# Scan stage: five of GpSimd's 27 products with B go back to VectorE

### What does this kernel compute?

```python
def step(h, inp):                      # for each of 1024 positions
    dt_t, B_t, C_t, x_t = inp
    h = jnp.exp(dt_t[:, :, None] * A) * h + (dt_t * x_t)[:, :, None] * B_t[:, None, :]
    y_t = jnp.einsum('ben,bn->be', h, C_t)
    return (h, y_t)
...
out_fwd, out_rev = (out2[:Bb], out2[Bb:, ::-1])
out = (out_fwd + out_rev) * 0.5 + x_flat
```

### Which lines change?

Units 22, 38, 51, 65 and 147 leave the list: B of these units is spread by TensorE and multiplied by VectorE, and their DMA, GpSimd product and ScalarE copy go. Tiles counted from zero are k // 16, so four of them lie in tiles 1 to 4 and the last in tile 9. The ring of two buffers of `b_rep` is filled in the order of the list, so later units use the other buffer where an odd number of units before them has left.

```diff
-POOL_UNITS = (4, 18, 22, 36, 38, 46, 51, 53, 65, 68, 80, 83, 97, 99, 113, 117, 126, 130, 136, 147, 153, 163, 165, 177,
+POOL_UNITS = (4, 18, 36, 46, 53, 68, 80, 83, 97, 99, 113, 117, 126, 130, 136, 153, 163, 165, 177,
               181, 185, 189)
```

### Where does the old version spend its time?

The page is one execution under the profiler, slowest core; times in us unless marked ns, Lnnn a source line. Parts: engine busy times, 40 slices in busy tenths (PEclk is TensorE's granted clock), DMA queues, the critical chain, the costliest instruction groups (busy, mean ns, idle before and its releaser), DMA issues. The chain is left out here.

```text
span 1129.6 us, 9635 instructions
## 1 busy us (share of the span) xinstructions
PE 1032.7 (91%) x3278; PEld 370.6 (33%) x3278; DVE 921.2 (82%) x616; ACT 566.8 (50%) x602; POOL 919.4 (81%) x369
## 2 busy tenths in 40 slices
PE   7899998989999999999997987989999999999468
PEld 2233233333333333333332323334333333333122
DVE  1399898979999989999999899930396979989883
ACT  5766849798866666766667644320201112011212
POOL 0179999999998989999999998710298989989990
PEclk9879999999999999999999899999999999999779
DMA  3233556644556453656454756358695988946202
GB/s 89 97 135 134 201 161 172 198 160 145 192 163 182 148 174 133 178 159 221 151 191 149 186 151 213 120 120 156 128 154 95 155 150 118 168 94 98 45 1 79
DMA packets 112769, 162.78 MB, mean 144 GB/s; under 512 B 63962, under 2 KB 76992, under 8 KB 112720
## 3 DMA queue, kind: packets, MB, share of 16 engines
q1 hardware_dynamic: 109264, 155.17, 52.7%
q10 hardware_dynamic: 3456, 6.99, 2.2%
HBM read 137.43 MB, written 11.23 MB: 132 GB/s over the span
## 5 line engine op out<-in xcount | busy, mean ns | idle before, releaser
L754 POOL TENSOR_TENSOR hc<-h,c_rep 128x1024 f32<-128x1024 f32 x191 | 447.1, 2359 | 32.4 <-DVE h L807 30.0
L807 DVE TENSOR_TENSOR_SCAN h<-a,bu 128x1024 f32<-128x1024 f32 x192 | 436.6, 2283 | 24.2 <-ACT bu L635 7.2
L452 PE MATMUL y_ps<-hc,ident 128*128 128x512 f32 x768 | 374.9, 612 | 17.1 <-POOL hc L754 16.7
L625 ACT ACTIVATE a<-dt,a_neg 128x1024 f32<-128x1024 f32 x192 | 216.0, 1143 | 146.3 <-DVE h L807 116.8
L452 PEld LDWEIGHTS y_ps<-hc,ident 128*128 128x128 f32 x768 | 141.7, 192 | 218.6 <-issue 168.9
L794 DVE TENSOR_TENSOR bu<-bu,u 128x1024 f32<-128x1024 f32 x165 | 199.6, 1209 | 14.7 <-PE bu L422 12.9
L1261 POOL TENSOR_TENSOR prod_p<-vw,at 128x3584 f32<-128x3584 f32 x18 | 130.4, 7242 | 83.0 <-ACT at L1220 81.8
L1135 PE MATMUL sc_ps<-x,w_up 128*64 128x480 f32 (+3 forms) x672 | 141.1, 570 | 1.4 <-DMA x<-qk 1.4
L1135 PE MATMUL sc_ps<-x,w_low 96*64 96x480 f32 (+6 forms) x672 | 136.6, 556 | 0.0
L1208 ACT ACTIVATE sc<-sc_ps,rel 128x512 f32<-128x512 f32 x24 | 16.5, 687 | 232.8 <-PE sc_ps L1135 232.8
L422 PE MATMUL bu<-st,pick 96*128 96x512 bf16 (+1 forms) x438 | 102.7, 394 | 26.9 <-DVE h L807 23.8
(11 more groups left out here) (137 smaller groups left out, 985.1 us busy)
## 6 DMA issues: line engine op xcount, KB each, us to landing
c_rep<-bc_d SPq DMA_DIRECT2D x128, 512.0 KB, 3.8
c_rep<-bc_d SPq DMA_DIRECT2D x128, 256.0 KB, 4.0
vw<-v_d SPq DMA_DIRECT2D x24, 532.0 KB, 9.3
x<-qk SPq DMA_DIRECT2D x66, 140.0 KB, 4.5
b_rep<-bc_d SPq DMA_DIRECT2D x17, 512.0 KB, 5.0
b_rep<-bc_d SPq DMA_DIRECT2D x20, 256.0 KB, 5.1
scores_d<-sc ACTq DMA_DIRECT2D x48, 98.0 KB
at<-scores_d SPq DMA_DIRECT2D x48, 98.0 KB, 4.6
```

The lines of the kernel that those rows point to most:

```text
L452: mm = pe.matmul(y_ps[:, cols(th)], ident[:, :], hc[:, k % HC_RING, cols(th)], start=(n == 0 and d == 0), stop=(n == N_ST - 1))
L625: nc.scalar.activation(a[:, k % A_RING, :], dt[:, tile % 2, :], ACT.Exp, scale=a_neg[:, kind_of(tile), n:n + 1]).then_inc(exp_done, 1)
L754: nc.gpsimd.tensor_tensor(hc[:, k % HC_RING, :], h[:, k % H_RING, :], c_rep[:, k % C_RING, :], ALU.mult).then_inc(hc_done, 1)
L807: nc.vector.tensor_tensor_scan(scan_order(h[:, k % H_RING, :], d), scan_order(a[:, k % A_RING, :], d), scan_order(bu[:, k % 2, :], d), 0.0 ...
```

### How fast was the old version?

| | |
|---|---|
| measured | 1130.6 us |
| profiled execution, its own time | 1131.42 us |
| its span | 1129.6 us |
| TensorE busy | 1032.7 us (91%) |
| VectorE busy | 921.2 us (82%) |
| GpSimd busy | 919.4 us (81%) |
| ScalarE busy | 566.8 us (50%) |
| first and last scan start | 56.1 and 729.0 us |

### What happened to the run time?

The kernel needs nearly the same time, 0.35% less.

The changed kernel took 1126.34 us (median of 17 runs, 1122.4 to 1133.47), the kernel before 1130.53 us in the same comparison (17 runs, 1127.75 to 1135.32). The ratio is 0.9965, 95% interval 0.9948 to 0.9982: about 4 us faster, between 2.0 and 5.9. The execution in the first trace of the changed kernel took 1128.42 us, with a span of 1126.6 us.

The account below looks back on a forecast made before the run. The prediction took GpSimd as the limit in tiles two to five of the scan stage, with VectorE next: about 9.3 us of waiting gone against 6.0 us of added work, a 3.3 us gain, giving 1127 us, range 1120 to 1133 us.

Parts of the forecast that it names:

- GpSimd is late, so its product reaches the copy late: Tiles two to five of the scan stage: late GpSimd delays ScalarE's copy, so VectorE's scan waits 7.2 us in two waits.
- Its rival: Same tiles: waits come from ScalarE's and TensorE's own order and stay, adding the whole 6.0 us, 1136.6 us; no separate chance.
- The price of the products: Five moved units: each gives VectorE 1.21 us more work, 6.0 us in all, all of it on the path.
- nothing in return for unit 147 in the tenth tile: Ninth-to-tenth-tile unit: may add its 1.2 us with no return, as no rows show VectorE waiting for GpSimd; included in 6.0 us.
- 9.3 us of VectorE's waiting: From 112 to 281 us: VectorE's idle time could fall from 15.9 to 6.6 us, so about 9.3 us can go.
- unhurried stretch: From 337 to 393 us, where GpSimd has room: VectorE idle 2.2 us per 56 us, taken as the level reachable.
- the sum: Over the scan stage: about 9.3 us of waiting goes and 6.0 us of work comes, a gain of 3.3 us.

### Why the time came out as forecast, and the reason did not

The forecast was 1127 us in a range of 1120 to 1133, most likely within 0.5%; measured were 1126.34 us, 0.35% less than before.

**The main cause.** VectorE stood idle in two places where its scan needed a product of GpSimd that ScalarE had to copy first: 3.3 us before unit 38 and 3.9 us before unit 53. The change takes unit 38's copy off the path, so that 1.2 us of VectorE's own work stand where 3.3 us of waiting stood: its scan starts 3.50 us after the one before instead of 5.61. And it puts unit 51's product ahead of the second pause, which swallows it; the copy that ends this pause comes 1.0 us earlier, as ScalarE has one copy less to run, and units 51 to 53 take 10.9 us instead of 11.85. With units 38 and 51 alone moved the kernel took 1126.95 us, 0.9954 of the time before (0.9941 to 0.9966): all of the gain. With units 22, 65 and 147 alone moved it took 1130.1 us, 0.9985 (0.9969 to 1.0001).

**The step that failed: "GpSimd is late, so its product reaches the copy late."** GpSimd was the fullest engine there, 56.00 us busy of 56, but its product for unit 38 was done at 179.2 us, the buffer for the copy was free at 182.3 us, and the copy began at 188.03 us; for unit 53 product and buffer were ready 6.3 us ahead of the copy. ScalarE runs its jobs in order, and the softplus of the next tile (182.6 to 188.0 us, with a table load of 1.28 us) or the layer norm (two table loads between 236 and 240 us) stood before the copy. ScalarE is busy for 44 of 56 us in the one stretch and 52 of 57 in the other, which says nothing of the place of one copy in its queue. The row that names the releaser said ScalarE; the prediction went one engine further back without looking when GpSimd had finished. Its rival, that these waits come from ScalarE's own order of work, was right about that; but the rival had them stay, and with unit 38's copy gone and one copy less ahead of unit 53 they fell from 7.2 to 1.6 us.

The Trainium skill, in "Perfetto Trace Analysis", section "Identifying the Most-Contended Engine", says to optimise first the engine with the highest occupancy. Here that was GpSimd in the stretch concerned; but with GpSimd still making all five products, unused, the pause before unit 38 went all the same. The Trainium skill, in the next section of "Perfetto Trace Analysis", "Optimization Strategy", says to look for what each gap of the engine that one optimises waits for; done for VectorE, it led to the two copies.

**Where GpSimd did count.** With VectorE making the five products and GpSimd still making them too, unused, the kernel took 0.9992 of the time before (0.9975 to 1.001). Unit 38 kept its gain; unit 53's scan came 1.5 us later than in the changed kernel, since ScalarE waited for TensorE's sum (1.1 us) and for GpSimd's product of unit 51 (0.4 us) ahead of the copy. Units 51 to 53 then took 12.45 us, more than the 11.85 of the kernel before. So the gain at the second pause does hang on GpSimd, by a longer way than the prediction's: in the kernel before ScalarE had no wait there, and GpSimd would have been late only once VectorE had become faster. It hangs on ScalarE's copy of unit 51 as well: with GpSimd relieved and that copy still run, units 51 to 53 took 11.83 us, and the kernel 0.9987 of the time before (0.9971 to 1.0003).

**The price of the products was right.** VectorE's busy time rose from 921.2 to 927.2 us, the 6.0 us forecast. The prediction had all of it on the path, with nothing in return for unit 147 in the tenth tile; in fact most of the products fell in or ahead of a wait that became shorter by about as much: unit 38's and 51's in the two pauses, and units 65 to 67 together take 11.86 us instead of 11.94, 147, 149 and 160 10.5 instead of 10.3. Only 22 and 23 take 0.4 to 0.8 us more.

**The waiting that went lay elsewhere in part.** The forecast let 9.3 us of VectorE's waiting go, all between 112 and 281 us: from 15.9 us down to the idle share of an unhurried stretch. There it fell by 4.8 us in the first traces of the two kernels (15.9 to 11.2) and by 7.9 us in the second (16.0 to 8.1). The difference between the two traces of the changed kernel goes with TensorE's clock (0.97 against 1.00 in two of the three stretches), and the unhurried stretch itself had 2.2 us of idle time in one trace of the kernel before and 3.7 us in another. Over the whole scan stage VectorE's idle time fell by 10.7 us in the first traces (43.1 to 32.4) and by 11.8 us in the second (40.6 to 28.8), so 5.9 and 3.9 us went outside those tiles, where the forecast had none; in the first pair 3.0 us of that lay at unit 166, in a dip of TensorE's clock. That the sum came within 1 us of the measured time is therefore luck in part.

**What stays open.** The differences at units 38 and 51 to 53 add up to 3.0 us; with the units that came later in both traces of the changed kernel (0.4 us at 22 and 23, 0.35 at 138, a net 0.3 elsewhere) some 2 us are left, and the time fell by 4 (2.0 to 5.9). Unit 163, 0.8 to 1.2 us earlier, is not counted, as both traces of the kernel before have a dip close to it. Whether the rest is fewer or cheaper dips of TensorE's clock was not settled, nor what the five missing loads of B are worth. One dip, at unit 55, goes with 1.7 us (units 54 to 56 in 13.2 us, and in 11.5 us where it is absent). It showed in both traces of the kernel before, in one of two of the changed kernel and in those with GpSimd's work or ScalarE's copies kept, and it was absent from the one trace with units 38 and 51 moved and from that with the other three moved, where both pauses were still there.

### What carries over to other kernels?

When a wait names an engine that copies or forwards, read two times before blaming the engine behind it: when the data was ready, and when the forwarder began; and look when the buffer that it writes was free. A gap of several microseconds behind both, with the forwarder busy throughout, means the forwarder's order of work, not the producer's speed. Work handed to a busy engine is cheap where it falls ahead of a wait that something else ends, so the choice of which units to move can matter more than how many: here two of five brought the whole gain. After the first wait is shortened, another engine can take its place, as GpSimd does behind the second pause when it is not relieved. And where executions of one kernel differ by as much as the effect, compare intervals unit by unit over two traces of each kernel: what differs between the two is not the change. What repeats can be the change, but need not be: the dip at unit 55 stood in both traces of the kernel before (6.17 and 6.20 us) and in one of two of the changed kernel.

### What did the runs show of the hardware?

TensorE's granted clock falls to half at places that differ between two executions of the same kernel. In the first trace of the kernel before it was 0.50 from 630 to 638 us, the lower of its two levels (0.68 on the mean from 626 to 642 us), after TensorE had waited 1.4 us for GpSimd; in the second trace it was 1.00 from 630 to 638 us. The same four matmuls took about twice as long in the first (3.78 us at 633.56 us; 1.98 us at 633.40 us in the second and at the five other places of the first):

```profile
628.14 2.49 PE L452 MATMUL y_ps<-hc,ident 128*128 128x512 f32 x4 [1.44 <-POOL hc L754]
...
633.56 3.78 PE L441 MATMUL y_ps<-y,ident 128*128 128x512 f32 x4
```

The 8 units around it took 31.25 us from scan to scan, against 27.42 us in the second trace.

A table load on ScalarE takes 1.28 us and the next activation begins at once: loaded from 183.65 us, activation at 184.94 us, and the activation before had ended at 183.63 us. The Trainium skill, in "ScalarE: Activation LUTs", section "What ACT_TABLE_LOAD costs", gives about 1283 ns for the load and about 1380 ns more for a drain at every change of set. The trace agrees with the first; it shows no drain around these loads.
